# Fused attention and Hadamard FFN layer: weights scaled row by row, loaded once, and prepared in the order up, down, gate

### What does this kernel compute?

```python
def _L0_attn_ref(x, ...):              # D = 512, 16 heads of 32, compressed width 128
    c_kv = x @ W_dkv + b_dkv
    v = (c_kv @ W_uv + b_uv)           # per head
    c_q = x @ W_dq + b_dq
    q = rotary(c_q @ W_qr + b_qr)      # the part without rotation has width 0
    k = rotary(x @ W_kr + b_kr)
    attn = softmax(q @ k.T / sqrt(32))
    return (attn @ v) @ W_o + b_o

def _L0_ffn_ref(input, SU_ug, SU_dp, Wscale_ug, Wscale_dp, W_up, W_gate, W_down):
    x = fwht(x * SU_ug) / SCALE        # fwht: normalized Walsh-Hadamard transform, n = 512
    x_up = x @ W_up.T * (Wscale_ug[:INTER] * SCALE)      # INTER = 2048, SCALE = 64
    x_gate = x @ W_gate.T * (Wscale_ug[INTER:] * SCALE)
    x = silu(x_gate) * x_up
    x = fwht(x * SU_dp) / SCALE        # n = 2048
    return x @ W_down.T * (Wscale_dp * SCALE)

x = x + layernorm(attn(layernorm(x)))
x = x + layernorm(ffn(layernorm(x)))
```

### Which lines change?

The pass that looks for the largest value of W_up and W_gate is gone (`ldx` 4 to 11, `fmx`). Each chunk of these weights is loaded once, its maximum is taken for every row (`rmx`), and each row is multiplied by a power of two of its own (`row_scale`). Since a row of W_up or W_gate is a hidden unit, its factor comes out again per unit: `half_gate` and the new `h_scale` have one column for each of the 16 groups of 128 units, made by `hmx` and `fsc`, and the tanh and gelu items read a column where they read a scalar or a constant. The maximum of W_down is still taken in a pass ahead. SU_ug gets a factor of its own (`suf`). The stages now run up (`ut`, `uh` 0 to 15), down (`dy`, `dz`), gate (`ut`, `uh` 16 to 31), with other buffers for chunks. All three lists of all engines are new, and with them the sets of items that go to the second and third PSUM slot; the 56 `warm` matmuls stay 56. The diff, cut to its core:

```diff
 FRONT = dict(
     PE="""
-        aturn.0 aturn.1 aback.0 bos warm.7 warm.7 aback.1 c.1 c.0 proj.0.0 proj.0.1 warm.7 warm.7 proj.1.0
-        warm.3 warm.3 warm.3 warm.5 warm.4 v.0 warm.10 smax.0.0 smax.0.1 smax.0.2 smax.0.3 smax.0.4 smax.0.5
-        smax.0.6 smax.0.7 smax.0.8 smax.0.9 smax.0.10 smax.0.11 smax.0.12 smax.0.13 smax.0.14 smax.0.15 proj.1.1
-        v.1 v.2 dy.0 v.3 dy.1 st.0 st.1 dy.2 st.2 st.3 dy.3 st.4 dy.4 dz.0 proj.2.0 smax.1.0 dy.5 smax.1.1
-        smax.1.2 smax.1.3 smax.1.4 st.5 dz.1 st.6 st.7 st.8 av.0.0 st.9 dy.6 av.0.1 smax.1.5 smax.1.6 smax.1.7
...
+        ut.0 ut.1 aturn.0 ut.2 ut.3 aturn.1 aback.0 bos uh.0 aback.1 uh.1 uh.2 ut.4 uh.3 ut.5 c.1 ut.6 ut.7 c.0
+        proj.0.0 uh.4 ut.8 proj.0.1 uh.5 ut.9 v.0 uh.6 ut.10 uh.7 warm.7 warm.7 ut.11 proj.1.0 ut.12 warm.7
+        warm.7 uh.8 smax.0.0 smax.0.1 smax.0.2 smax.0.3 smax.0.4 ut.13 smax.0.5 uh.9 ut.14 smax.0.6 smax.0.7
+        smax.0.8 warm.3 warm.3 warm.3 smax.0.9 smax.0.10 warm.5 smax.0.11 uh.10 smax.0.12 smax.0.13 warm.4
+        smax.0.14 ut.15 smax.0.15 proj.1.1 v.1 v.2 warm.10 uh.11 uh.12 v.3 dy.0 st.0 st.1 st.2 dy.1 uh.13 st.3
+        dy.2 uh.14 st.4 st.5 dy.3 uh.15 smax.1.0 proj.2.0 dy.4 dz.0 smax.1.1 smax.1.2 smax.1.3 smax.1.4 dz.1
...
-        scale = sb("scale", [P, 7], F32)
+        scale = sb("scale", [P, 8], F32)
         c_bias = sb("c_bias", [P, 2], F32)
-        exp_scale = sb("exp_scale", [P, 1], F32)
-        eps_y = sb("eps_y", [P, 1], F32)
-        eps_f = sb("eps_f", [P, 1], F32)
-        half_gate = sb("half_gate", [P, 1], F32)
-        mhalf = sb("mhalf", [P, 1], F32)
+        scalars = sb("scalars", [P, 4], F32)
+        exp_scale, eps_y, eps_f, mhalf = (scalars[:, k:k + 1] for k in range(4))
+        half_gate = sb("half_gate", [P, NJ], F32)
+        h_scale = sb("h_scale", [P, NJ], F32)
...
-        RAW_AT = [gate_part(2), gate_part(0), gate_part(1), gate_part(2), gate_part(0), gate_part(2), gate_part(0), gate_part(2),
-                  x2_16, gate_part(0), x2_16, x2_16]
-        CUT_AT = [up_part(c) for c in range(4)] + [gate_part(1), up_part(3), gate_part(1), up_part(3)] + [
-            gate_part(1), high_room, gate_part(1), high_room]
+        o_16 = oT[:].rearrange("p g i s -> p (g i s)")
+        seen = [o_16.bitcast(F32), up_part(3).bitcast(F32)]
+        RAW_AT = [gate_part(3), x2_16, gate_part(3), x2_16, x2_16, o_16, x2_16, o_16, gate_part(0), gate_part(1), x2_16, x2_16]
+        CUT_AT = [up_part(0), up_part(1), up_part(2), up_part(3), gate_part(2), gate_part(0), gate_part(1), gate_part(3),
+                  gate_part(2), gate_part(0), gate_part(1), high_room]
         raw = [t.bitcast(F32) for t in RAW_AT]
         cut = [t.rearrange("p (i n) -> p i n", i=2) for t in CUT_AT]
-        turned = [t.rearrange("p (k i n) -> p k i n", k=4, i=2) for t in (gate_part(3), low_room)]
+        TURN_AT = ((high_room, low_room), (x2_16, low_room), (gate_part(3), low_room))
+        turned = [[t.rearrange("p (k i n) -> p k i n", k=4, i=2) for t in pair] for pair in TURN_AT]
...
             def chunk(k):
 
                 m, c = divmod(k, 4)
-                if m == 0:
+                if m == 1:
                     return a["W_down"].rearrange("(o p) n -> p o n", p=P)[:, c, :]
-                return a[("W_up", "W_gate")[m - 1]].rearrange("(i p) n -> p i n", p=P)[:, 4 * c:4 * c + 4, :]
+                return a[("W_up", "W_down", "W_gate")[m]].rearrange("(i p) n -> p i n", p=P)[:, 4 * c:4 * c + 4, :]
 
             def into(tile, k):
-                return tile if k < 4 else tile.rearrange("p (i n) -> p i n", i=4)
+                return tile if k // 4 == 1 else tile.rearrange("p (i n) -> p i n", i=4)
 
             def ldx(b, k):
                 if k >= 2:
                     sp.wait_ge(m_seen, k - 1)
-                sp.dma_start(into(seen[k % 2], k), chunk(k)).then_inc(m_loaded[k % 2], 16)
+                sp.dma_start(seen[k % 2], chunk(4 + k)).then_inc(m_loaded[k % 2], 16)
 
             def raw_(b, k):
-                if k < 3:
-                    sp.wait_ge(a_lo, 4 * k + 4)
-                if k in (3, 4):
-                    sp.wait_ge(cut_lo, k - 2)
-                if k in (5, 6, 7):
-                    sp.wait_ge(cut_lo, k - 1)
-                if k == 8:
-                    sp.wait_ge(m_seen, 12)
-                if k >= 9:
-                    sp.wait_ge(cut_lo, {9: 7, 10: 9, 11: 11}[k])
+                if k in (2, 3, 4, 6, 7, 11):
+                    sp.wait_ge(cut_lo, {2: 1, 3: 2, 4: 4, 6: 5, 7: 6, 11: 11}[k])
+                if k == 5:
+                    sp.wait_ge(m_seen, 4)
+                if k in (8, 9):
+                    sp.wait_ge(t_filled, 32)
+                if k == 10:
+                    sp.wait_ge(q_filled, 28)
                 sp.dma_start(into(raw[k], k), chunk(k)).then_inc(r_loaded[k % 3], 16)
...
             def dy(b, n):
                 n0, m1 = divmod(n, 4)
                 if n == 0:
-                    pe.wait_ge(cut_lo, 4)
-                    pe.wait_ge(a_third, 1)
-                if n:
-                    pe.wait_ge(t_done, n)
+                    pe.wait_ge(cut_lo, 8)
+                pe.wait_ge(t_done, 16 + n)
                 for c in range(4):
                     for m0 in range(4):
                         blk = 4 * m1 + m0
                         for i in range(2):
-                            mm = nc.tensor.matmul(ps[:, 5, c * P:(c + 1) * P], cut[c][:, i, blk * P:(blk + 1) * P],
+                            mm = nc.tensor.matmul(ps[:, 5, c * P:(c + 1) * P], cut[4 + c][:, i, blk * P:(blk + 1) * P],
                                                   (ident[:], minus)[sign(n0, m0)], start=m0 == i == 0, stop=m0 == 3 and i == 1)
                 mm.then_inc(t_filled, 1)
 
-            def mixed(q, k):
-
-                if q == 0:
+            def mixed(q, k, part):
+
+                if q == 1:
                     pe.wait_ge(bo_sum, 2)
                 if q >= 2:
                     pe.wait_ge(q_done, q - 1)
                 for m in range(4):
                     for i in range(2):
-                        mm = nc.tensor.matmul(ps[:, 6 + q % 2, :], had[sign(k, m)], turned[q // 4 % 2][:, m, i, :],
+                        mm = nc.tensor.matmul(ps[:, 6 + q % 2, :], had[sign(k, m)], part[:, m, i, :],
                                               start=m == i == 0, stop=m == 3 and i == 1)
                 mm.then_inc(q_filled, 1)
 
             def dz(b, n):
-                pe.wait_ge(t_done, 4 * (n // 4) + 4)
-                mixed(n, n % 4)
+                pe.wait_ge(t_done, 16 + 4 * (n // 4) + 4)
+                mixed(16 + n, n % 4, turned[1][n // 4 % 2])
 
             def ut(b, n):
                 c, kt = divmod(n, 4)
-                pe.wait_ge(cut_lo, 4 + c + 1)
-                pe.wait_ge(t_done, 16 + n)
+                pe.wait_ge(cut_lo, (c if c < 4 else c + 4) + 1)
+                if n:
+                    pe.wait_ge(t_done, n if c < 4 else 16 + n)
                 for i in range(2):
                     for j in range(4):
                         mm = nc.tensor.transpose(ps16[:, 5, i * 512 + j * P:i * 512 + (j + 1) * P],
-                                                 cut[4 + c][:, i, j * 512 + kt * P:j * 512 + (kt + 1) * P], ident[:])
+                                                 cut[c if c < 4 else c + 4][:, i, j * 512 + kt * P:j * 512 + (kt + 1) * P], ident[:])
                 mm.then_inc(t_filled, 1)
 
             def uh(b, n):
-                pe.wait_ge(t_done, 16 + 4 * (n // 4) + 4)
-                mixed(16 + n, n % 4)
+                c = n // 4
+                if n == 0:
+                    pe.wait_ge(had_made, 1)
+                pe.wait_ge(t_done, (0 if c < 4 else 16) + 4 * c + 4)
+                mixed(n if c < 4 else 16 + n, n % 4, turned[0 if c < 4 else 2][c % 2])
...
             def cut_(b, k):
 
                 sc.wait_ge(r_loaded[k % 3], 16 * (k // 3 + 1))
-                sc.wait_ge(d_scaled if k < 4 else f_scaled, 1)
-                if k == 4:
-                    sc.wait_ge(cut_lo, 3)
-                if k >= 5 and k != 9:
-                    sc.wait_ge(t_filled, {5: 16, 6: 20, 7: 24, 8: 28, 10: 36, 11: 40}[k])
-                if k == 9:
+                if k // 4 == 1:
+                    sc.wait_ge(d_scaled, 1)
+                    if k < 7:
+                        sc.wait_ge(a_lo, (4, 8, 12)[k - 4])
+                else:
+                    sc.wait_ge(row_max, (k if k < 4 else k - 4) + 1)
+                if k == 3:
+                    sc.wait_ge(m_seen, 4)
+                if k in (8, 9, 10):
+                    sc.wait_ge(t_filled, 32)
+                if k in (9, 10):
+                    sc.wait_ge(cut_lo, k)
+                if k == 11:
                     sc.wait_ge(put[0], 16 * 8)
                     sc.wait_ge(put[1], 16 * 8)
-                if k < 8:
-                    factor = small["dscale"][:, k:k + 1] if k < 4 else small["rscale"][:, 0:1]
```

(125 more changed lines are left out.)

530 lines of the change are left out of this document (254 added, 276 removed), and 10 rows, old and new, of tables (MIDDLE, UPPER).

### What does the profiler show before the change?

One profiled execution on the slowest core, in us unless ns is written; L12 is line 12 of the kernel. 1 busy time (PEld: TensorE's weight loads), 2 busy tenths in 40 slices (PEclk: granted clock), 3 DMA queues, 4 the chain that ended last, 5 costly groups with the idle time before them and its releaser, 6 DMA issues.

```text
span 1918.8 us, 46271 instructions
## 1 busy us (share of the span) xinstructions
PE 1840.0 (96%) x18248; PEld 1290.2 (67%) x18248; DVE 1264.4 (66%) x2669; ACT 1136.3 (59%) x2003; POOL 945.6 (49%) x990
## 2 busy tenths in 40 slices
PE   3789899999999999999999999999999999999997
PEld 1366555777667776777667776777677767777775
DVE  7788565776677766776667767776677666764322
ACT  4568997565546664566557564656456655664321
POOL 3625554454455545555456445555446545544322
PEclk9799999999999999999999999999999999999999
DMA  8866523544354434454364433543445435432442
GB/s 218 221 182 146 138 62 46 132 106 111 67 146 97 105 90 105 111 120 102 78 144 100 111 78 118 115 100 95 116 116 107 110 67 146 104 74 61 116 111 72
DMA packets 351959, 213.15 MB, mean 111 GB/s; under 512 B 284160, under 2 KB 285440, under 8 KB 350720
## 3 DMA queue, kind: packets, MB, share of 16 engines
q1 hardware_dynamic: 343536, 198.72, 42.9%
q10 hardware_dynamic: 8208, 11.48, 2.2%
HBM read 122.06 MB, written 20.98 MB: 75 GB/s over the span
## 4 chain that ended last, share of the span: by engine, by line
PE 80%; DVE 5%; issue 4%; DMA 4%; ACT 4%; POOL 1%; SPq 1%; POOLq 0%; ACTq 0%; DVEq 0%
PE ps L1000 30%; PE ps L1025 16%; PE ps L936 5%; PE ps L947 5%; PE ps L926 5%; PE ps L958 5%; PE ps L992 4%; PE ps L837 3%; PE ps L961 3%; DMA qT<-tok 2%; PE ps L895 2%; DVE mx L1491 1%; PE ps L905 1%; PE ps L825 1%; ACT p_hi L1176 1%
## 5 line engine op out<-in xcount | busy, mean ns | idle before, releaser
L1176 ACT ACTIVATE p_hi<-ps,exp_scale 128x512 f16<-128x512 f32 x512 | 341.3, 689 | 216.3 <-PE ps L947 209.3
L1602 POOL TENSOR_TENSOR p_lo<-p,p_hi 128x512 f16<-128x512 f32 x256 | 297.5, 1162 | 319.0 <-ACT p L1182 207.0
L1491 DVE TENSOR_REDUCE mx<-ps 128x1 f32<-128x512 f32 x512 | 332.9, 684 | 109.8 <-PE ps L936 107.2
L1000 PE MATMUL ps<-x2T,gate_w 128*128 128x256 f16 x3072 | 377.4, 273 | 1.6 <-DVE room L1539 1.2
L1000 PE MATMUL ps<-x2T,up_w 128*128 128x256 f16 x3072 | 377.3, 273 | 0.0
L1025 PE MATMUL ps<-room 128*128 128x512 f16 x1536 | 367.2, 379 | 0.3 <-DMA room<-down_mid 0.3
L1000 PEld LDWEIGHTS ps<-x2T,gate_w 128*128 128x128 f16 x3072 | 298.5, 98 | 56.1 <-DVE room L1539 4.9
L1000 PEld LDWEIGHTS ps<-x2T,up_w 128*128 128x128 f16 x3072 | 299.7, 98 | 49.0 <-issue 1.5
L1506 DVE TENSOR_TENSOR p_lo<-ps,p_hi 128x512 f16<-128x512 f32 x256 | 174.8, 687 | 171.4 <-ACT ps L1187 146.0
L1630 POOL TENSOR_TENSOR room<-room 128x256 f16<-128x256 f32 x256 | 173.7, 684 | 196.4 <-ACT room L1212 196.3
L1025 PEld LDWEIGHTS ps<-room 128*128 128x128 f16 x1536 | 148.9, 97 | 155.9 <-issue 1.8
(11 more groups left out here) (197 smaller groups left out, 2549.2 us busy)
## 6 DMA issues: line engine op xcount, KB each, us to landing
room<-down_mid SPq DMA_DIRECT2D x256, 256.0 KB, 3.0
xr<-in_x SPq DMA_DIRECT2D x34, 256.0 KB, 3.0
y_mid<-xr SPq DMA_DIRECT2D x32, 256.0 KB, 2.9
room<-y_mid ACTq DMA_DIRECT2D x32, 256.0 KB, 2.7
xa<-in_x SPq DMA_DIRECT2D x30, 256.0 KB, 3.9
out<-room SPq DMA_DIRECT2D x24, 256.0 KB, 2.5
x2T<-in_W_gate SPq DMA_DIRECT2D x5, 1024.0 KB, 6.2
gate_w<-in_W_down SPq DMA_DIRECT2D x4, 1024.0 KB, 7.4
```

The costliest lines, as they stand in the source:

```text
L1000: mm = nc.tensor.matmul(ffn_ps[i % 2][:, half * HALF:(half + 1) * HALF], weights[:, chunks[j // 4], kt, pw, j % 4 * P:(j % 4 + 1) * P], x2 ...
L1176: nc.scalar.activation(hi_buf(b, U)[:, 2 * j:2 * j + 2, :].rearrange("p h q -> p (h q)"), work[k], ACT.Exp, scale=exp_scale[:, 0:1]).then_ ...
L1491: nc.vector.tensor_reduce(mx[:, t, h:h + 1], work[k], AX.X, ALU.max).then_inc(sm_freed.sem, 1)
L1602: nc.gpsimd.tensor_tensor(lo, p32[:], hi, ALU.subtract).then_inc(p_low.sem, 1)
```

### How long did it take before?

| | |
|---|---|
| median of 2 executions | 1915.83 us (1913.87 to 1917.79) |
| the profiled execution's own time | 1920.64 us |
| its span in the trace | 1918.8 us |
| mean granted TensorE clock | 0.99 |
| TensorE matmul busy | 1840.0 us, 96% |
| TensorE weight load busy | 1290.2 us, 67% |
| VectorE busy | 1264.4 us, 66% |
| ScalarE busy | 1136.3 us, 59% |
| GpSimd busy | 945.6 us, 49% |
| moved by DMA | 213.15 MB |

### Faster or slower?

The edit cost 1.0% of the run time.

| | before | after |
|---|---|---|
| median of 2 executions | 1915.83 us | 1936.03 us |
| the profiled execution's span | 1918.8 us | 1935.4 us |
| mean granted TensorE clock | 0.990 | 0.986 |
| moved by DMA | 213.15 MB | 204.56 MB |

The change made the kernel slower: ratio 1.0105, 95% interval 1.0080 to 1.0129, about 20 us. The first view is the busy time by stretch of the changed kernel (stretch, its length, TensorE matmul, weight load, VectorE, ScalarE, GpSimd, granted clock, DMA share, GB/s), the answer to the earlier trace rows.

The account below looks back on a forecast made before the run. TensorE was taken to bound the kernel. Of 41 us moved, some 36 fit into idle time, less 6 for the later chain, less 5 where VectorE and ScalarE hold attention items: 25 us gained, 1891 us, range 1873 to 1911.

Parts of the forecast that it names:

- the per-row factors in the FFN items: In the FFN items a column of the same width replaces a constant; claimed to cost nothing on TensorE.
- the new cycle: New cyclic orders in the steady stretches, same matrix work per image; estimated to move 5 us either way.
- some 36 of the 41 us: Up-weight preparation moved to the start: 41 us of TensorE work, some 36 claimed to fit into idle time.
- 19 us idle from 28 to 120 us: TensorE at the start: busy 73.26 of 92 us after the first 28 us, the remainder read as idle.
- the first scores would be 6 us late: Start of the attention chain: one 1 MB load, one maximum and one cut now ahead, estimated at 6 us delay.
- The way to end slower that I named: Up-stage copies delay first softmax 20 us or more, TensorE's clock stays low, cycle loses 2 us per image: about 1935 us.
- the eight maxima by row: On VectorE, eight per-row maxima with short power-of-two chains replace eight whole-chunk maxima; claimed about even.

### Why was the prediction wrong?

**The main cause.** The forecast was 1891 us, a gain of 25. The changed kernel takes 1936.0 us where the kernel before took 1915.8, because the start of the program became longer: the first FFN matmul comes at 367.8 us in place of 341.2. The largest part that the runs tell apart is the gate stage. Its weights can be loaded only when the down stage has ended, since the cut parts of W_down now lie in the gate weights' own buffer; the first load is issued at 202.8 us, and loading, row maximum and cut then stand in the way of the transposes and, through the order of the lists, of the attention. From 212.9 to 227.0 us the chain that ended last (followed back from the last instruction, wait by wait) is the load of the second gate chunk (5.79 us), its row maximum (2.30 us) and its powers of two, and then the down item that stands behind them on VectorE.

With loads, row maxima and cuts of the gate chunks left out, and everything else in place, the changed kernel took 1920.7 us and its first FFN matmul came 16.6 us earlier, at 351.2 us. That is what the chain costs now, 16 us, and not yet what the change added. For that the whole gate stage was left out of both kernels: it cost 12 us before (1905.5 us without it) and costs 23 us now (1916.0 us without it). So 11 us of the 20, or 5 to 17 by the intervals, are its new place and form; the load chain of the kernel before was not taken away by itself.

The rest is in part open. The first scores come 20.5 us late, also where the gate chain is left out. With the up stage left out of each kernel the first FFN matmul came 5.3 us earlier before and 14.1 us earlier now; with the gate stage left out, 14.6 and 25.7. If such differences may be added, 8.8 and 11.1 of the 26.6 us at that point belong to the two stages, and 6.7 to neither. Against the 26.6 us stands what the rest of the program pays back: it needs 1551.0 us in place of 1561.0 from the first to the last gate matmul. The seven variants of the changed kernel that were run, which all keep its cyclic lists, needed 1549 to 1555 us for this, and the two variants of the kernel before 1558 and 1562. The new cyclic lists are the likely reason, but no run took them alone.

**Step by step.**

- That the per-row factors in the FFN items cost nothing on the path, and that the new cycle moves 5 us either way: the part behind the first FFN matmul moved 10 us, and to the good. The factors do cost time, but off TensorE: the VectorE operation that reads a column in place of the constant takes 484 ns where it took 424, and no TensorE instruction waits for it.
- That some 36 of the 41 us of the up stage's work would go into idle time at the start: they did not. My own reading had 19 us idle from 28 to 120 us, and 10 more where the work came from. Of the stage, 37.5 us of TensorE work now stand ahead of 120 us, yet TensorE was busy 78.45 us up to there in place of 73.34, at a clock of 0.94 from 28 us on in place of 0.85. The rest pushed other work back, most of it items of the down stage (21.4 us ahead of 120 us before, 2.2 us now).
- That this is a gain of some 36 us: this is the step that failed, and the largest miss in size. I counted the work moved as time won at the place that it left. With the up stage left out of the kernel before altogether, the time fell by 0.44%, 8 us, and the first FFN matmul by 5.3 us, though 41 us of TensorE work and much of ScalarE's were gone. Left out of the changed kernel it gave 0.50%, 10 us: between the two places there is 1 us, not 36. A TensorE that is busy 130 of 140 us there is not what sets the end: the attention of the first image, item by item over four engines, runs at nearly the same times without the up stage, and the clock falls to 0.74 from 180 to 260 us when the filling work is missing. How much of the missing gain is the chain and how much the clock, these runs do not separate.
- That the first scores would be 6 us late: 20.5 us late (94.5 against 74.0). Leaving out the up stage brings 8.8 of them back; the other 11.7 are there without it. The trace shows where the 8.8 us can be: from 44.3 to 75.0 us the chain that ended last stays on VectorE, and 13.4 us of it are row maxima, their powers of two and low-part items of the up stage. For the other 11.7 us it shows one place: the fourth block of normed input is finished on VectorE at 50.9 us, behind maxima and an up item, where it was finished at 24.9 us before; GpSimd's list holds the low parts of the attention weights behind it. No run tested this place alone (the one that moved this item ahead moved much else, and its first scores came at 112.5 us). I had priced one load, one maximum and one cut, and not that in lists followed in order an attention item waits for every item of the other stage that stands ahead of it. A delay here was passed on where it was made larger: with the attention items put ahead in the lists, which made the last matmul of the first scores 45 us later, the kernel took 44 us more.
- The gate weights: nothing stood for them in the sum, so they were put at nothing, and I did not ask when their chunks can be loaded. The stage measured 11 us more than before, which is the main cause above. In the order down, up, gate the chunk behind the down stage could be fetched 65 us ahead of its use, because the cut parts of W_down lay in the up weights' buffer. I saw the new buffer table and read no time from it.
- The way to end slower that I named, ScalarE and VectorE copies of the up stage ahead of the first scores, with 20 us of delay, did happen, with a better clock than before and not a low one. Its 1935 us met the measured 1936 by luck: the cycle that was to lose 2 us per image gained 1.5, and the gate stage was not in the sum.

**A port between two engines.** In the row maximum of the second gate chunk an operation on 128x4 elements took 3.59 us on VectorE; the same one took 0.17 us for the first chunk. GpSimd's cut of a chunk, 4.06 us, ran from 220.56 to 224.62 us, and the operation ended at 224.65:

```profile
220.56 4.06 POOL L1601 TENSOR_TENSOR gate_w<-gate_w 128x2048 f16<-128x2048 f32 x1 [2.11 <-ACT gate_w L1097]
```

By the Trainium skill, "SBUF — State Buffer", section "Who interferes with whom", VectorE in a two-port mode and GpSimd contend for a shared pair of ports, and the loser is blocked for the whole of the other's instruction. By that rule the small operation waits for the end of the cut, and this trace agrees: the two end 0.03 us apart. The same happened at 68.25 us, where such an operation took 3.83 us and ended at 72.08, GpSimd's cut at 72.05. Both stand in the chain that ended last, in which they are 7.1 us longer together than two operations of 0.17 us. So the eight maxima by row, which I priced as about even with the eight whole ones, carry a further cost in the small operations behind them; how much of the 20 us it is, no run shows.

### What carries over to other kernels?

Before work is moved out of a stretch, ask what the stretch would take without it: leaving it out of the kernel before is one run, and here it said 8 us where the sum said 36. With a change of stage order, write down for every load the earliest time at which its buffer is free; a stage whose input has to land in the buffer of the stage ahead of it begins with a load, a reduction and a cut that nothing hides. In lists that engines follow in order, an item inserted ahead of a long dependent chain can be paid with its waiting time and not only with its busy time: here VectorE's small operations of 0.17 us stood for 3.6 and 3.8 us in the chain.

### What did the runs show of the hardware?

The granted clock of a stretch did not go by TensorE's busy time alone. From 180 to 260 us it was 0.98 in the kernel before (72.18 us busy) and 0.74 with the up stage left out of it (60.46 us busy), but 0.94 in the changed kernel without its gate stage (62.53 us busy):

```profile
180.00:260.00 80.00, 62.53 (x618) 34.01 (x616) 53.73 (x97) 46.37 (x76) 24.71 (x24) 0.94 0.38 90
```

How much a lower clock took back of what leaving work out gave, no run shows. The VectorE operation on a 128x256 tile from PSUM took 484 ns with a column as its scalar and 424 ns with a constant, 60 ns for each of 256 items; in the changed kernel ScalarE waited for it and TensorE did not. Row maxima of a 128x2048 chunk (four columns out) took 2.28 us, as long as one maximum over the whole chunk (2.28 us); what was added are the four small operations behind it, 0.17 to 0.18 us each where nothing blocked them.
